# Gate vectors on GpSimd, and the end of the first attention in two portions: tile 0, then tiles 1 to 3 between tile 0's rotations

### What is the reference?

```python
mod = (silu(c) @ wmod)                          # sa, ca, ga, sb, cb, gb
ga = (2 * (ga >= 0) - 1) * maximum(abs(ga), 0.25)      # gb alike
h = layernorm(x) * (1 + ca) + sa
# first attention
keys, values = unit(h @ Wk.T + bk), h @ Wv.T + bv      # quaternions
memory = cumsum(quat_mul(values, keys))
retrieved = quat_mul(memory, quat_conj(keys)) / sqrt(positions)
x = x + ga * (h + layernorm(retrieved) @ Wo.T + bo)
# six layers on layernorm(x) * (1 + cb) + sb
for i in range(6):
    x = attn_layer(shift_tokens(x), Wqkv[i], q_scale[i], k_scale[i], Wo[i]) + x
    x = ffn_layer(shift_tokens(x), ln_g[i], ln_b[i], W1[i], b1[i], W2[i], b2[i]) + x
out = x0 + gb * x
```

### What does the change do?

The gates (sign and size of mod, and the products with ga) are computed on GpSimd with the same number of instructions, where VectorE did them ahead of the biases of the first group. ScalarE squares the keys of group 0 ahead of the second modulation, and those of group 1 behind the fourth. The end of the first attention is computed for tile 0 alone; the sums, layer norms and Wo products of tiles 1 to 3 follow among tile 0's projections and rotations, and tile 1 is rounded directly behind the fourth rotation. The masks of tile 0 wait for the whole xT, as the biases did and do. The diff, cut to its core:

```diff
+
+            def gates():
+
+                pool.wait_ge(mod_copied, 1)
+                pool_linked(pool.tensor_scalar(sign, mod[:, :], 0.0, None, ALU.is_ge))
+                pool_linked(pool.tensor_scalar(sign, sign, 2.0, -1.0, ALU.mult, ALU.add))
+                pool_linked(pool.tensor_tensor(size, mod[:, :], sign, ALU.mult))
+                pool_linked(pool.tensor_scalar(size, size, 0.25, None, ALU.max))
+                pool_linked(pool.tensor_tensor(mod[:, :], size, sign, ALU.mult))
+                pool.wait_ge(in_woa, 16)
+                pool.wait_ge(in_row, 16)
+                pool_linked(pool.tensor_tensor(wo_ga, woa, ga, ALU.mult))
+                pool_linked(pool.tensor_tensor(diag_ga, ident, ga, ALU.mult))
+                pool.tensor_tensor(bo_ga, row[0:1, R_BO:R_BO + D], ga[0:1, :], ALU.mult).then_inc(ga_ready, 1)
+
             pool.wait_ge(in_ident, 16)
+            gates()
...
-            deviations(4, 0, 4)
-            deviations(5, 0, 4)
+            deviations(4, 0, 1)
+            deviations(5, 0, 1)
+            deviations(6, 1, NT - 1)
...
                     add_halves(g + 2, 0, 0)
+                if g + 2 == 0:
+                    deviations(7, 1, NT - 1)
+                if live(g + 2):
...
             normalised_group(2)
+            squared_keys(0)
             modulated(1)
             normalised_group(3)
+            modulated(2)
             act.wait_ge(in_cst, 16)
             act.activation(b_rows, one, ACT.Copy, scale=vec[:, V_B:V_B + 1])
+            modulated(3)
             act.wait_ge(ga_ready, 1)
             act.activation(wo_g, wo_ga, ACT.Copy, scale=vec[:, V_G:V_G + 1]).then_inc(wo_scaled, 1)
-            squared_keys(0)
-            modulated(2)
+            squared_keys(1)
             act.wait_ge(wo_centred, 1)
             act.activation(wo_c, ps[:, 6, 0:D], ACT.Copy).then_inc(wo_ready, 1)
-            squared_keys(1)
-            modulated(3)
-
...
+                if g + 2 == 0:
+                    copy_retrieved(1)
...
+                if g + 2 == 0:
+                    start_x(1)
...
+            project_kv(2, 0)
+            transpose_x(3)
+            project_kv(2, 1)
             pe.wait_ge(in_cst, 16)
             pe.wait_ge(mod_copied, 1)
             pe.wait_ge(wo_scaled, 1)
             pe.matmul(ps[:, 6, 0:D], cst[:, C_CEN:C_CEN + P], wo_g, start=True, stop=True).then_inc(wo_centred, 1)
-            project_kv(2, 0)
-            transpose_x(3)
-            project_kv(2, 1)
...
-            transpose_retr(0)
...
+            def transpose_normed(some):
+
+                pe.wait_ge(x3h_done, some + 1)
+                if some == 0:
+                    pe.transpose(ps[:, 6, 0:P], x3h[:, 0:P], ident).then_inc(x3h_trans, 1)
+                else:
+                    pe.wait_ge(terms_done, NT)
+                    for t in range(1, NT):
+                        mm = pe.transpose(ps[:, 5, t * P:t * P + P], by_tile(retr)[:, t, :], ident)
+                    mm.then_inc(x3h_trans, 1)
+
+            transpose_retrieved(0)
             attention_out(0)
-            transpose_retr(1)
...
@@ -955,6 +993,9 @@
                     pe.wait_ge(shifted, g)
                 if g >= 1:
                     pe.wait_ge(shifted, g)
+                else:
+                    pe.wait_ge(x_started, 2)
+                    pe.wait_ge(x_rest, 2)
...
+                if g + 2 == 0:
+                    transpose_retrieved(1)
+                    attention_out(1)
...
+                if g + 2 == 0:
+                    transpose_normed(1)
...
-            gates()
             with_biases(0)
...
-            for half in range(2):
...
+            def multiply_terms(t):
+
+                c4 = slice(512 * t, 512 * t + 512)
                 split = lambda b: b.rearrange("p (q c i) -> p q c i", c=4, i=4)
-                m4 = ps[:, 5, c].rearrange("p (q i) -> p q i", i=4).unsqueeze(2).broadcast_to([P, 64, 4, 4])
-                linked(v.tensor_tensor(split(terms[:, c4]), m4, split(factors[:, c4]), ALU.mult))
-                v.tensor_reduce(retr[:, c], terms[:, c4].rearrange("p (q i) -> p q i", i=4), AX, ALU.add).then_inc(retr_done, 1)
-            v.wait_ge(retr_done, 2)
-            statistics(by_tile(retr), 0)
-            v.tensor_tensor(var1[:, 0:NT], stat2[:, 0:NT, 1], cst[:, C_EPS:C_EPS + NT], ALU.add).then_inc(ln_var, 1)
-
-            v.wait_ge(attn1_out, 1)
-            v.wait_ge(ln_inv, 4)
-            for t in range(NT):
-                v.scalar_tensor_tensor(x1[:, t, :], ps[:, 0, t * P:t * P + P], rstd[:, t:t + 1], x1[:, t, :], ALU.mult, ALU.add).then_inc(chain, 1)
-            links[0] += NT
-            v.wait_ge(chain, links[0])
-            statistics(x1[:, :, :], 0)
-            variances(0, 4)
-            v.wait_ge(ln_inv, 5)
-            for t in range(NT):
-                ins = v.tensor_scalar(by_tile(x3h)[:, t, :], x1[:, t, :], stat2[:, t, 0:1], rstd[:, t:t + 1], ALU.subtract, ALU.mult)
-                if t in (0, NT - 1):
-                    ins.then_inc(x3h_done, 1)
-
+
+            def sum_terms(t):
+
+                v.wait_ge(terms_done, t + 1)
+                v.tensor_reduce(retr[:, t * P:t * P + P], terms[:, 512 * t:512 * t + 512].rearrange("p (q i) -> p q i", i=4), AX, ALU.add).then_inc(retr_done, 1)
+
+            def retrieved_variances(first, n):
+
+                v.wait_ge(retr_done, first + n)
+                statistics(by_tile(retr)[:, first:first + n, :], first)
+                v.tensor_tensor(var1[:, first:first + n], stat2[:, first:first + n, 1], cst[:, C_EPS + first:C_EPS + first + n], ALU.add).then_inc(ln_var, 1)
+
+            def add_retrieved(some, first, n):
+
+                v.wait_ge(attn1_out, some + 1)
+                v.wait_ge(ln_inv, 4 + 2 * some)
+                for t in range(first, first + n):
+                    v.scalar_tensor_tensor(x1[:, t, :], ps[:, 7, t * P:t * P + P], rstd[:, t:t + 1], x1[:, t, :], ALU.mult, ALU.add).then_inc(chain, 1)
+                links[0] += n
+                v.wait_ge(chain, links[0])
+                statistics(x1[:, first:first + n, :], first)
+                variances(first, n)
+
+            def normalise_x(some, first, n):
+
+                v.wait_ge(ln_inv, 5 + 2 * some)
+                if some:
+                    v.wait_ge(retr_trans, 2)
+                for t in range(first, first + n):
+                    to = by_tile(retr)[:, t, :] if some else x3h[:, 0:P]
+                    ins = v.tensor_scalar(to, x1[:, t, :], stat2[:, t, 0:1], rstd[:, t:t + 1], ALU.subtract, ALU.mult)
+                ins.then_inc(x3h_done, 1)
+
+            multiply_terms(0)
+            sum_terms(0)
+            retrieved_variances(0, 1)
+            multiply_terms(1)
+            add_retrieved(0, 0, 1)
+            multiply_terms(2)
+            normalise_x(0, 0, 1)
+            multiply_terms(3)
...
-                if live(g + 2):
+                if live(g + 2) and g + 2 != 1:
                     round_x(g + 2)
                 if live(g + 1):
                     inv_norms(g + 1, 8)
-                if live(g + 2):
+                if live(g + 2) and g + 2 != 1:
                     rest_of_x(g + 2)
                 if live(g):
                     output(g, 1)
+                if g + 2 == 0:
+                    for t in range(1, NT):
+                        sum_terms(t)
                 if live(g + 2):
                     rotate(g + 2, 0)
+                if g + 2 == 0:
+                    retrieved_variances(1, NT - 1)
+                if live(g + 2):
                     rotate(g + 2, 1)
+                if g + 2 == 0:
+                    add_retrieved(1, 1, NT - 1)
                 if live(g + 3):
                     side_sums(g + 3)
                 if live(g + 2):
                     rotate(g + 2, 2)
+                if g + 2 == 0:
+                    normalise_x(1, 1, NT - 1)
                 if live(g + 3):
                     side_rotate(g + 3)
                 if live(g + 2):
                     rotate(g + 2, 3)
+                if g + 2 == 0:
+                    start_rest()
+                    round_x(1)
+                    rest_of_x(1)
             for j in range(OUT_TILES):
                 finish(j)
 
```

More of the change, by code:

```diff
@@ L209, in program @@
             sem(n) for n in ("bound_done", "pre_prod", "pre_rows", "mem_summed", "base_done", "retr_done", "retr_trans", "retr_copied"))
+        terms_done = sem("terms_done")
         attn1_out, x3h_done, x3h_trans, x_started, x_rest = (
@@ L573, in _, with copy_retrieved, start_x @@
                 weights_high(0, j)
-            for half in range(2):
[L576 to L583, removed]
+            def copy_retrieved(some):
+                tiles_ = (slice(0, P), slice(P, N))[some]
+                act.wait_ge(retr_trans, some + 1)
+                act.activation(retrT[:, tiles_], ps[:, 4, tiles_], ACT.Copy).then_inc(retr_copied, 1)
+            def start_x(some):
+                r = slice(0, 64)
```

(47 more changed lines are left out.)

### What does the profiler show before the change?

How to read it: one execution, slowest core, us unless ns; L and a number is a source line. 1 busy time by engine, 2 the same in 40 slices (tenths; PEclk the granted TensorE clock), 3 DMA queues, 4 the chain that set the end, 5 groups by cost and what they waited for, 6 DMA issues and landing times.

```text
span 452.1 us, 11583 instructions; the slowest of 8 cores (450.5 to 452.1 us)
## 1 busy us (share of the span) xinstructions
PE 399.8 (88%) x4378; PEld 320.6 (71%) x4397; DVE 346.5 (77%) x788; ACT 320.9 (71%) x574; POOL 302.2 (67%) x221
## 2 busy tenths in 40 slices
PE   2668549999999999999999999999999999999784
PEld 2455327777778788787787877878788777786663
DVE  3689765748797888978879788797887978878333
ACT  2653023738888788888888898888988878787652
POOL 6349318756788777877778877778887785665200
PEclk9888756969999999999999999999999999999986
DMA  7863713213527265672556624656346343151400
GB/s 170 210 213 95 204 61 92 51 72 70 125 83 175 68 127 120 204 148 61 128 127 204 141 84 107 127 203 141 96 94 145 139 94 106 38 143 48 94 1 17
DMA packets 24518, 52.27 MB, mean 116 GB/s; under 512 B 2800, under 2 KB 7408, under 8 KB 24464
## 3 DMA queue, kind: packets, MB, share of 16 engines
q1 hardware_dynamic: 24464, 51.53, 44.3%
HBM read 41.10 MB, written 10.42 MB: 114 GB/s over the span
## 4 chain that ended last, share of the span: by engine, by line
PE 37%; POOL 28%; DVE 14%; issue 13%; ACT 5%; DMA 2%; SPq 0%; POOLq 0%; DVEq 0%; ACTq 0%
POOL u L424 11%; POOL sq L430 9%; PE ps L922 9%; PE ps L1012 7%; PE ps L892 7%; PE ps L1079 5%; DVE tr L1369 5%; PE ps L1088 3%; ACT sq L591 3%; POOL tabl L392 2%; POOL frs L442 2%; DMA tr<-in_x 2%; PE ps L1052 2%; POOL u L437 2%; PE ps L959 1%
## 5 line engine op out<-in xcount | busy, mean ns | idle before, releaser
L1369 DVE TENSOR_TENSOR tr<-ps,tabl 128x1024 f32<-128x1024 f32 x76 | 91.7, 1224 | 44.9 <-ACT sq L591 44.7
L424 POOL TENSOR_TENSOR u<-tr 128x512 f32<-128x512 f32 x76 | 96.8, 1278 | 21.9 <-DVE tr L1369 21.9
L437 POOL TENSOR_TENSOR u<-u,rn 128x1024 f32<-128x1024 f32 x38 | 71.6, 1905 | 38.8 <-DVE rn L1176 38.8
L892 PE MATMUL ps<-whi,xs 128*128 128x512 f32 x228 | 74.5, 409 | 0.0
L430 POOL TENSOR_TENSOR sq<-sq 128x1024 f32<-128x1024 f32 x19 | 45.2, 2381 | 18.8 <-ACT sq L591 18.8
L591 ACT ACTIVATE sq<-ps 128x512 f32<-128x512 f32 x76 | 45.5, 599 | 17.3 <-PE ps L892 14.5
L892 PE MATMUL ps<-wlo,xs 128*128 128x512 f32 x114 | 56.4, 494 | 1.4 <-DVE tr L1369 0.7
L892 PEld LDWEIGHTS ps<-whi,xs 128*128 128x128 f32 x228 | 45.2, 199 | 5.9 <-issue 0.3
L641 ACT ACT_TABLE_LOAD x38 | 48.8, 1283 | 0.7
L618 ACT ACTIVATE kT<-ps 64x512 f32<-64x512 f32 x76 | 44.8, 589 | 3.9 <-PE ps L922 1.7
L922 PE MATMUL ps<-cst,u 128*128 128x128 f32 x304 | 43.6, 276 | 0.7 <-POOL u L437 0.6
(11 more groups left out here) (199 smaller groups left out, 803.7 us busy)
## 6 DMA issues: line engine op xcount, KB each, us to landing
vf<-v_scratch SPq DMA_DIRECT2D x76, 256.0 KB, 5.4
v_scratch<-vs SPq DMA_DIRECT2D x19, 512.0 KB, 2.7
wraw<-in_wqkv SPq DMA_DIRECT2D x18, 512.0 KB, 8.3
wo<-in_wo SPq DMA_DIRECT2D x6, 512.0 KB, 9.2
w<-in_w SPq DMA_DIRECT2D x6, 341.0 KB, 9.7
w<-in_w SPq DMA_DIRECT2D x6, 192.0 KB, 8.7
od<-in_w SPq DMA_DIRECT2D x3, 341.0 KB, 4.9
tr<-in_x SPq DMA_DIRECT2D x3, 256.0 KB, 8.1
```

The lines of the kernel that those rows point to most:

```text
L424: pool.tensor_tensor(uh[:, j, :, :, lo], th[:, j, :, 0, :, lo], th[:, j, :, 1, :, hi], ALU.add).then_inc(added, 1)
L437: pool.tensor_tensor(x, x, rn[:, g % 2, j * H:j * H + H].unsqueeze(2).broadcast_to([P, H, DH]), ALU.mult).then_inc((q_normed, k_normed)[j], 1)
L892: mm = pe.matmul(ps[:, (QK_BANK + V_BANK)[c], :], xs[:, g % 2, x, :], w[TILES[g][0] % 2][:, cols], start=(i == 0), stop=(i == 2))
L1369: v.tensor_tensor(tr[:, c, :, :].rearrange("p s (h d) -> p s h d", d=DH), q, cs, ALU.mult).then_inc(rotated, 1)
```

### What were the times without the change?

| | before |
|---|---|
| median of 3 runs | 455.36 us (455.07 to 455.42) |
| profiled execution, its own time | 454.0 us |
| span of its slowest core | 452.1 us |
| busy: PE, DVE, ACT, POOL | 399.8, 346.5, 320.9, 302.2 us |
| all 76 rotations (L1369, 128x1024) | 91.7 us, 1224 ns each |
| granted TensorE clock at 45 to 63, 63 to 71, 71 to 77, 77 to 81, 81 to 100, 100 to 140 us | 0.66, 0.50, 0.78, 0.50, 0.81, 1.00 |
| PE busy in the same stretches | 7.47 of 18, 7.02 of 8, 5.58 of 6, 4.00 of 4, 17.25 of 19, 38.71 of 40 us |

### What was predicted before the run?

In the first 77 us a chain through VectorE sets the pace, no engine full. Tile 0 8.6 us earlier, about 5 given back, leaves tile 1 3.5 earlier; 3.2 net after the clock: 452.2 us, range 449.8 to 454.7.

### Faster or slower?

Run time went up by 0.53%.

The changed kernel is slower: 457.73 us median against 455.02 us for the kernel before on the same chip, ratio 1.0053 with a 95% interval of 1.0037 to 1.0069, about 2.4 us.

A forecast was written before the change was run, and what follows sets the result against it.

The forecast's parts named there:

- The gates leave VectorE, but the second key reduction comes only 1.4 us earlier, and this reaches the terms.: Prologue: without 2.8 us of gates, the second reduction, behind both later modulations on ScalarE, starts about 28.0 instead of 29.46.
- From the first terms to tile 0's first projection, 14.05 us become 6.85.: End of first attention, tile 0 alone: terms and sums shrink from 4.9 to 1.4 us; first projection 8.6 us earlier.
- The sums, norms and additions put between the rotations take VectorE about 6 us, and they and the wait for the transposes give about 5 us back.: Tile 0's rotations: VectorE's work for tiles 1 to 3, about 6 us, delays projections 4 and 5; about 5 us lost.
- From the biases to tile 1's first projection it takes 5.3 us again, up to 1.4 more at the lower clock.: Biases to tile 1: 5.3 us, tile 1 starting about 73.5 instead of 77.00; slow biases up to 1.4 us more.
- The strongest way to a slower time: the transposes wait 3 us longer than summed, the second reduction gains nothing, the biases run slow, 456.5 us.: Slower case: transposes ahead of projections 4 and 5 wait, reduction gains nothing, biases slow: 456.5 us; slower had chance 0.10.

### Why the prediction missed: a faster start that was paid back twice over

I had forecast 452.2 us, a gain of 3.2; the ratio came out at 1.0053, a loss of 2.4 us, outside my range of 449.8 to 454.7 us. The main cause: the end of the first attention for tiles 1 to 3, moved between tile 0's rotations, makes TensorE wait 5.86 us ahead of their transposes, half of it because GpSimd's fold of the squares blocks VectorE's normalisation of these tiles, and after this pause TensorE runs at 1.2 GHz through two projections and 36 bias products. With GpSimd's fold held back until VectorE has normalised these tiles, the same kernel takes 0.9968 of the time before; with most of the remaining pause of 2.97 us also filled with unused matmuls, 0.9891.

Step by step:

- *The gates leave VectorE, but the second key reduction comes only 1.4 us earlier, and this reaches the terms.* Right for the reduction on most cores: counted from nbias, VectorE's last instruction ahead of the gates, it came after 11.7 us before and after 10.4 on five of the eight cores, 11.0 to 11.1 on two, and 11.7, with no gain, on core 3, the slowest. The full gain reached the first product of the terms on two cores only (30.2 us after the same instruction, against 31.4 before). On core 0 it was 0.4 us, as VectorE waited 2.36 instead of 1.55 us for TensorE's last sums. TensorE was granted 0.60 at 36 to 43 us there, against 0.76 before; but core 7 was granted 0.60 too and had the full gain, so why the others lost it stays open. With the gates and the order of squares, modulations and centring changed alone the kernel took 0.9991 of the time before (0.9973 to 1.0009), not told apart from no change.
- *From the first terms to tile 0's first projection, 14.05 us become 6.85.* They became 7.32. On the mean of the cores the projection began 7.2 us earlier, on core 0 7.8, where I had said 8.6.
- *The sums, norms and additions put between the rotations take VectorE about 6 us, and they and the wait for the transposes give about 5 us back.* This is the step that failed by most. From tile 0's first projection to the biases it took 8.45 us on core 0, so by this step 13.5; it took 16.0 on every core. The work put at 6 us took 8.8 on core 0, and it would be 5.9 had the three normalisations taken 0.85 us instead of 3.73. One alone takes 0.34 us, as in the kernel before, where GpSimd was idle beside them; here they ran beside GpSimd's fold of 2.32 us and its addition of 1.25 us. With the fold moved behind them and nothing else changed they took 0.85 us, and TensorE's pause fell to 2.97 us. On the mechanism the Trainium skill, SBUF — State Buffer, section "Who interferes with whom", says of VectorE in a two-port mode and GpSimd: "Whoever issues first gets the shared pair for the whole instruction; the other fully blocks (not throttle)". It counts tensor_scalar among the operations that can enter such a mode, if their operands meet its conditions. This trace agrees: the fold began at 64.21, the first normalisation at 64.35, and this one lasted 2.26 us, to within 0.1 us of the fold's end at 66.53.
- *From the biases to tile 1's first projection it takes 5.3 us again, up to 1.4 more at the lower clock.* The direction was foreseen, the size was not: 7.1 us, 1.8 more, of which I had subtracted only a little. The 36 bias products took 6.84 us instead of 4.25 on core 0. I took the last 12 of before, 1.94 us, for the price at the lower clock, but they were granted 0.64 on the mean; at 0.50 the 12 take 2.42 us and the first 24 took 4.55 against 2.45. Filling the pause with 22 matmuls whose results nobody reads brought the clock back to 1.00 for the projections, the first 24 products to 2.5 to 2.8 us, and the kernel from 1.0053 to 0.9995, though TensorE did more work and waited as long for VectorE. The Trainium skill, TensorE: Matmul & The Clock Gate, Part 1, says that a hardware monitor gates TensorE's clock by how busy it has lately been. These traces agree: behind the filled pause 1.00 was granted, behind the idle one 0.50.
- *The strongest way to a slower time: the transposes wait 3 us longer than summed, the second reduction gains nothing, the biases run slow, 456.5 us.* Its first and third parts happened, with 2.5 us for the wait, and the second on the slowest core alone. I had named it and given all slower times one chance in ten. Its sum is wrong, too: on top of the forecast of 452.2 us, 3 us for the wait, 1.4 for the reduction and the 1.1 of the biases that I had not yet subtracted make 457.7. That this is the time measured is in part luck, as the wait was shorter and the biases longer.

The gain thus went into a new wait and a lower clock in the 23 us from tile 0 to tile 1, where the kernel before needed 13 to 14. On core 0 tile 1 began at 78.54 us where I had said 73.5: 0.8 us of the difference lie ahead of tile 0, 2.5 in the wait, 1.8 from the biases on. The time fits the traces: on the mean of the cores tile 0 began 7.2 us earlier, tile 1 began 2.6 us later, and the kernel took 2.4 us more.

The order of the work on TensorE had a share too. With projections 4 and 5 ahead of the transposes the kernel took 1.0020 of the time before, 1.5 us less than with the change. What stays open is why the clock rose early enough for fast biases on some cores and not on others: with the gates and the order of ScalarE and TensorE put back as before, and the end of the first attention still split, four cores took 3.7 to 4.0 us and four 6.8, three of each behind the same pause of 5.86 us and one of each behind 4.64. And the gain of the later fold and the filled pause together, 7.4 us, is somewhat more than that of each alone added up (6.5); the slowest core would explain this, but it was not tested apart and lies within the interval.

### What carries over to other kernels?

Before work is moved between the steps of a pipeline, look at what the other engines do at the place where it lands: an instruction priced at 0.34 us in a quiet stretch cost up to 2.26 beside GpSimd, and one wait on the engine off the critical path gave back 3.9 us. An idle pause of TensorE can cost more than its length: here what followed ran at the lower clock, and filling the pause with unused matmuls gave back 2.6 us. And a piece that itself must wait should not stand on TensorE ahead of work that is ready; putting two ready projections first gave back 1.5 us.

### What did the runs show of the hardware?

- A 128x128 f32 tensor_scalar of VectorE from SBUF to SBUF took 0.34 us alone, and 2.26 and 1.29 us beside a GpSimd tensor_tensor of 2.32 and one of 1.25 us; each ended within 0.1 us of GpSimd's instruction.
- Added TensorE work made a kernel faster: 22 matmuls of 128x512 in a pause of 5.86 us took 5.17 us and brought 2.6 us (1.0053 to 0.9995 of the time before).
- The clock fell during the bias products although the profile shows TensorE busy: behind the filled pause the stage ahead of them was granted 1.00 on core 0, the stretch of the last 12 was granted 0.50, and they took 2.42 us; where 1.00 was granted (the later fold, core 0) they took 1.33.
- Eight cores with the same program can differ by 3 us in one stage with the granted clock: the bias products took 4.0 us on a core granted 0.90 and 6.8 on one granted 0.50, behind equal pauses, and the time goes by the slowest core.
